# Padding ahead of the hidden tiles, and attention scores as two 64x64 matmuls a tile

### Which function is being tuned?

```python
h = tok(x, W, b)                                  # (128, 63, 128)
n = layernorm(h)
q, k, v = n @ Wq.T, n @ Wk.T, n @ Wv.T
attn = softmax(einsum('bqh,bkh->bqk', q, k), axis=1)
h = h + einsum('bqk,bko->bqo', attn, v)
n = layernorm(h)
w = scatter(softmax(top_6(n @ w_gate.T)))          # (tokens, 64)
y = einsum('tei,eid->ted', silu(n @ w1) * (n @ w3), w2)
h = h + einsum('ted,te->td', y, w) + (silu(n @ w_sg.T) * (n @ w_su.T)) @ w_sd.T
```

### What was edited?

`align` is a buffer that nothing reads or writes; it stands ahead of `hid_hi` and `hid_lo`. Each partition's share of it grows from 32 to 1952 bytes. In the score step the four 128x128 matmuls become eight, one for each sequence, with 64 columns of weights and 64 streamed columns; the two off-diagonal blocks of each tile are no longer written.

```diff
-        align = sb("align", [P, 8])
+        align = sb("align", [P, 488])
         hid_hi = sb("hid_hi", [P, HID_SLOTS, CW], F32R)
         hid_lo = sb("hid_lo", [P, HID_SLOTS, CW], F32R)
...
                 if name == "pe_score":
                     pe.wait_ge(s_ac, g * 8 + AC["pT"])
-                    group(g, pa3, lambda p: (xnT[:, p, :], pT[:, p, :]))
+                    for p in range(PT):
+                        for b in range(2):
+                            r = slice(b * TP, (b + 1) * TP)
+                            mm = nc.tensor.matmul(pa3[r, p, r], xnT[:, p, r], pT[:, p, r], start=True, stop=True)
+                    mm.then_inc(s_pe, 1)
```

### What did one profiled run look like?

How to read it: one execution, slowest core, us unless ns; L and a number is a source line. 1 busy time by engine, 2 the same in 40 slices (tenths; PEclk the granted TensorE clock), 3 DMA queues, 4 the chain that set the end, 5 groups by cost and what they waited for, 6 DMA issues and landing times.

```text
span 1719.4 us, 30323 instructions
## 1 busy us (share of the span) xinstructions
PE 1689.9 (98%) x7892; PEld 1385.2 (81%) x7892; DVE 1296.5 (75%) x2997; ACT 839.1 (49%) x1493; POOL 973.5 (57%) x1110
## 2 busy tenths in 40 slices
PE   6999999999999999999999999999999999999999
PEld 4888888888888888888888888888888888888887
DVE  8888888888757777777777777777777777777765
ACT  2111111111136666666656666665656665665655
POOL 5666666665425556565555556555555556555555
PEclk9999999999999999999999999999999999999999
DMA  3101100100024554454555554555555455555453
GB/s 97 29 29 29 29 29 29 29 19 10 16 59 108 133 138 113 113 144 113 126 120 128 118 137 118 117 134 122 124 123 126 111 137 122 120 127 131 111 136 80
DMA packets 120350, 164.69 MB, mean 96 GB/s; under 512 B 11556, under 2 KB 56092, under 8 KB 120320
## 3 DMA queue, kind: packets, MB, share of 16 engines
q1 hardware_dynamic: 120320, 164.34, 40.1%
HBM read 149.82 MB, written 14.45 MB: 96 GB/s over the span
## 4 chain that ended last, share of the span: by engine, by line
PE 78%; issue 8%; DVE 5%; POOL 4%; ACT 3%; DMA 1%; POOLq 0%; DVEq 0%; SPq 0%; ACTq 0%
PE u_ps L1039 7%; PE u_ps L1041 7%; PE u_ps L1040 7%; PE x_ps L1183 6%; PE x_ps L1184 5%; PE x_ps L1193 5%; PE x_ps L1189 5%; PE x_ps L1190 5%; PE x_ps L1197 5%; PE y_ps L1225 5%; PE y_ps L1222 5%; PE y_ps L1223 5%; POOL scaled L531 4%; PE u_ps L1061 3%; PE pa L1125 2%
## 5 line engine op out<-in xcount | busy, mean ns | idle before, releaser
L531 POOL TENSOR_TENSOR scaled<-sig,cbb 128x512 f32<-128x512 f32 (+1 forms) x512 | 649.9, 1276 | 531.7 <-ACT sig L666 482.3
L974 DVE TENSOR_TENSOR x_ps<-x_ps,scaled 128x512 f32<-128x512 f32 (+1 forms) x512 | 350.8, 688 | 268.3 <-POOL scaled L531 265.5
L666 ACT ACTIVATE sig<-x_ps 128x512 f32<-128x512 f32 (+1 forms) x544 | 322.6, 593 | 222.0 <-PE x_ps L1193 181.7
L672 ACT ACTIVATE hid_hi<-x_ps 128x512 fp32r<-128x512 f32 (+1 forms) x544 | 322.2, 592 | 218.4 <-DVE x_ps L974 201.5
L980 DVE TENSOR_TENSOR hid_lo<-x_ps,hid_hi 128x512 fp32r<-128x512 f32 (+1 forms) x544 | 365.4, 672 | 26.8 <-ACT hid_hi L672 25.2
L1183 PE MATMUL x_ps<-x_hi,w_hi 128*128 128x512 f32 (+1 forms) x544 | 229.4, 422 | 4.5 <-ACT x_hi L656 4.1
L566 ACT ACTIVATE at_hi<-ta_ps 128x512 fp32r<-128x512 f32 x63 | 37.8, 600 | 375.8 <-PE t_ps L1050 375.8
L1225 PE MATMUL y_ps<-hid_lo,w_hi 128*128 128x512 f32 (+1 forms) x544 | 213.4, 392 | 0.2 <-DVE hid_lo L980 0.2
L1184 PE MATMUL x_ps<-x_hi,w_lo 128*128 128x512 f32 (+1 forms) x544 | 213.2, 392 | 0.0
L1189 PE MATMUL x_ps<-x_hi,w_hi 128*128 128x512 f32 (+1 forms) x544 | 213.1, 392 | 0.1
L1222 PE MATMUL y_ps<-hid_hi,w_hi 128*128 128x512 f32 (+1 forms) x544 | 212.4, 390 | 0.0
(11 more groups left out here) (150 smaller groups left out, 2443.5 us busy)
## 6 DMA issues: line engine op xcount, KB each, us to landing
cbb<-routing_weights SPq DMA_DIRECT2D x240, 512.0 KB, 6.3
chunk<-ffw SPq DMA_DIRECT2D x16, 408.0 KB, 3.2
cbb<-routing_weights SPq DMA_DIRECT2D x14, 384.0 KB, 5.0
h_tokens<-h_sb SPq DMA_DIRECT2D x63, 64.0 KB, 1.5
h_attended<-h SPq DMA_DIRECT2D x32, 126.0 KB
h2c<-h_attended SPq DMA_DIRECT2D x15, 256.0 KB, 3.2
out<-y_sb SPq DMA_DIRECT2D x15, 256.0 KB, 3.1
h_tok<-h_tokens SPq DMA_DIRECT2D x30, 126.0 KB
```

Source lines behind the costliest of these rows:

```text
L531: nc.gpsimd.tensor_tensor(scaled[:, q % 2, 0:w], sig[:, q % 2, 0:w], cbb[:, k % 2, (q - 2) % BATCH, 0:w], ALU.mult).then_inc(s_sc, 1)
L666: nc.scalar.activation(sig[:, q % 2, 0:width(g)], x1_ps[:, q % 2, 0:width(g)], ACT.Silu).then_inc(s_silu, 1)
L672: nc.scalar.activation(hid_hi[:, k, 0:width(g)], x3_ps[:, X3_SLOT[q], 0:width(g)], ACT.Copy).then_inc(s_hi, 1)
L974: nc.vector.tensor_tensor(hid, hid, factor, ALU.mult).then_inc(s_h, 1)
```

### What were the times without the change?

| what | value |
|---|---|
| time, median of 3 runs | 1721.17 us (1720.74 to 1721.47) |
| the profiled execution's own time | 1721.16 us |
| its span | 1719.4 us |
| granted TensorE clock over the span | 0.999 |
| TensorE busy | 1689.9 us (98%) |
| VectorE / ScalarE / GpSimd busy | 1296.5 / 839.1 / 973.5 us |
| share of TensorE in the chain that ended last | 78% |

### What happened to the run time?

Change in run time: -0.65%.

The changed kernel takes 1709.89 us (median of 4 runs, 1708.23 to 1711.36) against 1721.11 us before: a ratio of 0.9935, 95% interval 0.9917 to 0.9952. The profiled execution took 1708.23 us with a span of 1706.4 us, 13.0 us shorter than the span before; the granted clock is 0.999 in both. About 2 us of these 13 lie ahead of the first 512-column mixture matmul, which starts between 560.1 and 562.4 us in the profiles of this case with the hidden tiles in either place, so they are scatter.

The account below looks back on a forecast made before the run. The prediction took TensorE as the bound and added 0 us for the offsets and 1.6 us for the scores to 1721.2 us, giving about 1723 us. It put 8 chances in 10 on 1711 to 1734 us.

Parts of the forecast that it names:

- That TensorE bounds the kernel: Whole kernel: TensorE is busy 1689.9 of 1719.4 us, so only what changes the spacing of its matmuls counts.
- the place of the hidden tiles: Mixture matmuls: moving hid_hi and hid_lo from 896 to 768 bytes modulo 2048 wins nothing, priced at 0 us.
- The step that failed: Mixture pair before the change: 0.232 us a matmul on x tiles, 0.230 on hidden tiles, so no loss at either offset.
- The way to the other side: Mixture: common offset takes 2 ns off each of 4,896 matmuls, about 1712 us; faster by over 0.2% had chance 0.24.
- The scores: Score step, eight records becoming sixteen: 0.8 us before, estimated loss 0.1 us a group, 1.6 us in all.
- a fixed cost a record: Score step: if each record's 0.1 us is fixed, sixteen take 1.6 us, costing 13 us over 16 groups.
- a load in proportion to the columns alone: Score step: if the weight load scales with columns, the step stays at 0.8 us.
- a third case: Score step: if two halves of the array work side by side, it shrinks by up to 0.4 us, 6 us in all.
- The sum: Whole kernel: 1721.2 us, plus 0 for offsets, plus 1.6 us for scores, about 1723 us.

### Why was the prediction wrong on the main term?

- **That TensorE bounds the kernel, so that only the spacing of its matmuls counts: right.** It is busy 98% of the span before and after, and the time follows the spacing, but for one wait: the one for each group's new x tile grew from 0.21 to 0.51 us.

- **That the place of the hidden tiles is worth nothing, priced at zero: wrong, and the main cause of the outcome.** With the padding alone the kernel took 1710.67 us against 1720.78 us, a ratio of 0.9946 (0.9930 to 0.9963). The step that failed compared, inside one pair of the mixture before, the matmuls on the x tiles (0.232 us from start to start) with those on the hidden tiles (0.230 us) and took their likeness to mean that the place costs nothing. Two things spoiled this comparison. First, the pair follows an inserted step, the matmuls of the gate, and behind the gate the matmuls on x run at this spacing with the hidden tiles in either place. The timeline of the changed kernel, right behind the gate:

```profile
996.01 0.39 PE L1188 MATMUL x_ps<-x_hi,w_lo 128*128 128x512 f32 x1
...
997.17 0.39 PE L1226 MATMUL y_ps<-hid_hi,w_hi 128*128 128x512 f32 x1
```

  These five steps take 1.16 us, 0.232 us each, as in the kernel before. Second, the loss is not laid to the matmul that streams from the bad place alone. It sets in there and lasts through the matmuls that follow it. The kernel before, where a pair had just settled on x:

```profile
883.00 0.39 PE L1189 MATMUL x_ps<-x_hi,w_hi 128*128 128x512 f32 x1
...
883.68 0.40 PE L1222 MATMUL y_ps<-hid_hi,w_hi 128*128 128x512 f32 x1
...
884.37 0.39 PE L1183 MATMUL x_ps<-x_hi,w_hi 128*128 128x512 f32 x1
...
885.76 0.40 PE L1222 MATMUL y_ps<-hid_hi,w_hi 128*128 128x512 f32 x1
...
886.45 0.39 PE L1183 MATMUL x_ps<-x_hi,w_hi 128*128 128x512 f32 x1
```

  Three steps on x take 0.68 us, 0.227 us each. Then come three on the hidden tiles in 0.69 us, and the six on x that follow take 1.39 us, 0.232 us each. So in the kernel before all nine of an undisturbed pair ran at 231 ns, though only three streamed from the bad place. A comparison that would have shown it stood in the same trace: the projection of the first stage, matmuls of the same size (128 columns of weights, 512 streamed), runs at 227 ns. 231.1 - 226.7 = 4.4 ns; over the 4,896 matmuls of the mixture that would be 22 us at most. It was not all had, since behind each inserted attention step the first three to ten steps are longer than 227 ns in the changed kernel too. From group 1 on, 283 of 509 pairs take at most 2.065 us in the changed kernel, and 32 before it: 251 pairs, 0.04 us each, 10.0 us. The pairs with an attention step in or shortly before them give another 3.2 us and the score steps 1.2 us. The stretches with the longer wait for the new x tile take back 3.6 us. That adds up to 10.8 us.

- **The way to the other side, a common offset that takes 2 ns off each matmul (1712 us): near in size, wrong in kind.** The spacing went from 231.1 to 226.7 ns in those 251 pairs and fell by less, or not at all, in the others. A common offset is neither needed nor enough. With the hidden tiles 1024 bytes from the x tiles modulo 2048 the kernel took 1709.70 us; with all streamed tiles of the mixture at one offset, but 128 bytes further from the weights, it took 1725.27 us, slower than before the change (1.0028, 1.0016 to 1.0041). When the weights were moved by the same 128 bytes it took 1708.44 us. So the distance from the streamed tile to the weights is what counts: 1.0% of the time hangs on 128 bytes. Reads of the streamed tile and loads of the weights run side by side in the profile: the load for the matmul of 971.10 us begins at 970.87 us, together with the matmul before it. The Trainium skill, "SBUF — State Buffer", section "Who interferes with whom", gives TensorE two read ports, one for the moving operand and one for the weights, and calls them independent. These runs do not bear that out: the spacing depends on where the two begin relative to each other. Whether the two reads meet in one part of the memory was not measured; the runs show the dependence on the distance and not what stalls. The buffers that the other engines use moved together with the streamed tiles, so these two runs do not by themselves rule out a part of theirs; that the loss sets in with the first matmul on a hidden tile speaks for the streamed reads.

- **The scores, between 0.8 and 1.6 us after the change and priced at a loss of 0.1 us a group: wrong in sign, small in size.** Sixteen 64-column records take 0.61 us, 0.038 us each against 0.1 us for the 128-column ones. That is less than half of the 128-column record, so it is neither a fixed cost a record nor a load in proportion to the columns alone; it is nearest to a third case that the prediction had named, that halves of the array work side by side, though no run shows the two halves at work. Half of the saving is lost at the start. The weight loads of the changed kernel show it:

```profile
970.87 0.19 PEld L1229 LDWEIGHTS y_ps<-hid_lo,w_hi 128*128 128x128 f32 x1
971.42 0.55 PEld L1154 LDWEIGHTS pa<-pT,xnT 128*64 128x64 f32 x16 [0.37 <-issue]
972.04 0.19 PEld L1187 LDWEIGHTS x_ps<-x_hi,w_hi 128*128 128x128 f32 x1
```

  The first load of the scores begins 0.32 us after the start of the matmul before it (971.10 us), where other loads begin together with that matmul. The Trainium skill, "TensorEngine Tiling (Array Packing)", section "Key Properties", says that a change of the tiling mode drains TensorE. The 0.37 us of idle load time in this row agree with that; before the change the first load of the scores began together with the matmul ahead of it, at 977.05 us. Net, 0.08 us a group is won, 1.2 us in all; with the new scores alone the kernel took 1718.94 us, a ratio of 0.9992 (0.9983 to 1.0002), which does not exclude no change.

- **The sum:** 1.6 us of loss forecast, 11 us of gain measured, of which 10 us are the place of the hidden tiles and 1 to 2 us the scores. The two halves run alone, 10.1 and 1.8 us, add up to the whole within the scatter of the runs.

### What carries over to other kernels?

Before a spacing of matmuls is taken as the floor, compare it with all stretches of the kernel that have matmuls of the same form, and not with its neighbours in the same chain, since a lost cadence spreads to them, nor with a pair right behind an inserted step, which is slow in any case. In a kernel whose matmuls each load new weights, write down where the streamed tiles and the weights begin: here a distance that is a multiple of 256 bytes ran at 227 ns, and one off it by 128 bytes at 231 to 234 ns. Such a loss is moved by any buffer that is added or resized ahead of a tile, so a change of 0.5 to 1% after an unrelated edit is worth a look at the addresses first.

### What did the runs show of the hardware that was not expected?

- fp32r matmuls of 512 columns, each with new weights, have two cadences at a granted clock of 0.999: 226.7 ns, which repeats from pair to pair (2.04 us for nine), and 231 to 234 ns.
- Which one is reached depends on the bytes between the streamed tile and the weights modulo 256: 0 fast, 128 slow. The distances 0, 128, 256 and 384 modulo 512 were seen; finer ones, of 32 or 64 bytes, were not tried.
- Three matmuls in nine at a bad distance cost 40 ns a pair, and nine in nine about 54 ns (231.1 and 232.7 ns a step, against 226.7). The short cadence needs three to ten steps to settle behind a matmul of another kind, and is lost again at the next one.
- Sixteen 64-column records of float32 take 0.61 us, but their first load begins 0.32 us after the start of the matmul before them, where others begin together with it.
